# Value sums moved to their heads' rows by DMAs and divided once a sequence, and a third bank taken in turn by scores and turned maxima

### Which function is being tuned?

```python
# x: 16 sequences x 512 positions x 128
xn = layernorm(x)
# attention: 16 heads of 8, causal, with a linear bias in the position
scores = q @ k.T / sqrt(8) + slope[h] * (k_pos - q_pos)
weights = softmax(where(causal, scores, -inf))
y = (weights @ v) laid out as 512 x 128
# routed feed-forward: 32 experts of 64, 8 taken of 2 of 4 groups, and a shared one
out = x + (y @ Wo.T + bo) + sum_e(w_e * down_e(silu(xn @ gate_e) * (xn @ up_e))) + shared(xn)
```

### What was edited?

The values of a head get eight columns of ones behind their eight columns, so that a group's sums come out as eight rows of values and eight rows of the same sum of weights a head. Eight DMAs a group copy these rows from SBUF to SBUF, the sums of weights into divisor_t and the values into heads_t, both laid out by heads over the partitions. Once a sequence VectorE takes the reciprocal of divisor_t and multiplies. The last group is not copied: a matmul with a matrix that picks one row spreads its sums of weights over the partitions, and its heads are projected with rows of Wo spaced alike, onto what the other three groups gave. The bank misc_ps, which took the transposes, takes its turn with the two score banks; the transposed maxima from the third group on are a turn of the same ring. Also, wo and two new constants are loaded late, the masks come by a transfer of their own instead of inside const, and the memset of the values is split in three.

```diff
--- before.py
+++ after.py
@@ -111,10 +110,10 @@
         bo, bq, bk = held("bo", [D, 1]), held("bq", [D, 1]), held("bk", [D, 1])
         wqk_raw = held("wqk_raw", [D, 2, D])
         wqk_hi, wqk_lo = held("wqk_hi", [D, 2, D], F32R), held("wqk_lo", [D, 2, D], F32R)
-        wv, wo, bv = held("wv", [D, D]), held("wo", [D, D]), held("bv", [P, D])
-
-        VALUES = TILES * HEADS * (DH + 1)
-        values = held("values", [P, B, VALUES + 32])
+        wv, bv = held("wv", [D, D]), held("bv", [P, D])
+
+        VALUES = TILES * HEADS * 2 * DH
+        values = held("values", [P, B, VALUES + BLOCK - 2 * DH])
 
         warm = held("warm", [P, 2])
         passing = held("passing", [P, S])
...
@@ -237,15 +241,34 @@
 
         early = [(-1, 0, ("xt", 0)), (XT1, 0, ("xt", 1))] + [(k, 1, ("logits", b)) for b, k in enumerate(LOGITS)] + [(SPREAD_AT, 2, ("wt", 0))]
         MISC = [use for _, _, use in sorted(early)] + [("max", 0), ("ffn", 0)]
-        for n in range(NG):
-            MISC.append(("sums", n - 1) if n else ("ffn", 1))
-            if n + 1 < NG:
-                MISC.append(("max", n + 1))
-            if n and n % GROUPS == 0:
-                MISC += [("heads", n // GROUPS - 1), ("project", n // GROUPS - 1)]
+        MISC += [("ffn", 1), ("max", 1), ("project", 0)]
         projections = [(QK_AT[b][w], w, ("kq"[w], b)) for b in range(B) for w in range(2)] + [(k, 2, ("values", b)) for b, k in enumerate(VALUES_AT)]
         BANK = [use for _, _, use in sorted(projections)] + [("max", r, i) for r in range(NM) for i in range(2)]
-        BANK += [("score", n, p) for n in range(NG) for p in range(NS)]
+
+        RING, LAST = 3, (0, 1, 3, 4)
+        home, displaced, latest = {}, {}, {2: ("max", 1)}
+
+        def give(use, n):
+            home[use], displaced[use], latest[n] = n, latest.get(n), use
+
+        turn = 0
+        for n in range(NG):
+            for p in range(NS):
+                BANK.append(("score", n, p))
+                if n == NG - 1:
+                    give(("score", n, p), LAST[p % len(LAST)])
+                elif n == 0:
+                    give(("score", n, p), p % 2)
+                else:
+                    give(("score", n, p), turn % RING)
+                    turn += 1
+                if (n, p) == (PROJECT_AT, PROJECT_BEHIND):
+                    give(("project", 0), turn % RING)
+                    turn += 1
+                if 0 < n < NG - 1 and p == TURN_BEHIND:
+                    BANK.append(("turn", n + 1))
+                    give(("turn", n + 1), turn % RING)
+                    turn += 1
         misc_use, bank_use = {u: n for n, u in enumerate(MISC)}, {u: n for n, u in enumerate(BANK)}
         MISC_READY = {u: n + 1 for u, n in misc_use.items()}
...
@@ -254,10 +277,22 @@
 
         def bank(*use):
 
-            if use[:2] == ("score", NG - 1):
-                return (score_ps + [quad[:, 2, :], quad[:, 3, :]])[use[2] % 4]
+            if use in home:
+                return (score_ps + [misc_ps[:, :], quad[:, 2, :], quad[:, 3, :]])[home[use]]
             return score_ps[bank_use[use] % 2]
 
+        def maxima_turned(engine, n):
+            if n < 2:
+                engine.wait_ge(misc_full, MISC_READY["max", n])
+            else:
+                engine.wait_ge(score_full, BANK_READY["turn", n])
+
+        def maxima_moved(engine, n):
+            if n < 2:
+                engine.wait_ge(misc_free, MISC_FREE["max", n])
+            else:
+                engine.wait_ge(score_free, BANK_READY["turn", n])
+
         HALF = TILES // 2
 
         def half(h):
...
@@ -266,9 +301,22 @@
 
 
         half_sums_ps = [sums_ps[:, 0:HALF * P], quad[:, 1, 0:HALF * P]]
-        half_turned_ps = [quad[:, 0, h * HALF * P:(h + 1) * HALF * P] for h in range(2)]
-        half_heads_ps = [quad[:, 2 + h, 0:HALF * P] for h in range(2)]
+        half_divisor_ps = [quad[:, 0, 0:HALF * P], misc_ps[:, 0:HALF * P]]
         half_project_ps = [quad[:, 2 + h, HALF * P:] for h in range(2)]
+
+        def place_divisors(engine, n, js, placed):
+
+            b, g = divmod(n, GROUPS)
+            for j in js:
+                to, at = g * BLOCK + j * DH, j * BLOCK + DH
+                engine.dma_start(divisor_t[b][to:to + DH, :], sums_t[n % 2][at:at + DH, :]).then_inc(placed, 16)
+
+        def place_heads(engine, n, js, placed):
+
+            b, g = divmod(n, GROUPS)
+            for j in js:
+                to, at = g * BLOCK + j * DH, j * BLOCK
+                engine.dma_start(heads_t[b][to:to + DH, :], sums_t[n % 2][at:at + DH, :]).then_inc(placed, 16)
 
         def of(b):
             return slice(b * TILES, (b + 1) * TILES)
...
@@ -343,9 +391,21 @@
                 sp.wait_ge(qk_lo_full, 2 * b + 2)
                 for g in range(GROUPS):
                     fill_rows(b * GROUPS + g)
-            for b in range(B - 1):
-                sp.wait_ge(misc_free, MISC_FREE["project", b])
-                sp.dma_start(dram["out"][:, b * TILES:(b + 1) * TILES, :], result[:, :, :]).then_inc(result_out, 16)
+            for n in range(NG - 1):
+                b, g = divmod(n, GROUPS)
+                sp.wait_ge(sums_moved, n + 1)
+                if n == 0:
+
+                    for dst, name in ((wo[:, :], "wo"), (wo_last[:, :], "wo_last"), (pick[:, :], "pick")):
+                        sp.dma_start(dst, dram[name]).then_inc(late_in, 16)
+                if n < NG - 2:
+                    place_divisors(sp, n, range(PER), divisors_placed[n % 2])
+                    place_heads(sp, n, range(PER), heads_placed[n % 2])
+                else:
+                    place_divisors(sp, n, range(0, HALF), divisors_placed[n % 2])
+                    place_heads(sp, n, range(0, HALF), heads_placed[n % 2])
+                    sp.wait_ge(misc_free, MISC_FREE["project", 0])
+                    sp.dma_start(dram["out"][:, 0:TILES, :], result[:, :, :]).then_inc(result_out, 16)
             for h in range(2):
                 tiles, _ = half(h)
                 sp.wait_ge(half_added, h + 1)
...
@@ -388,6 +448,8 @@
             inverse_deviation(0)
             inverse_deviation(1)
             normalise_second()
+            pool.memset(values[:, 0, S:], 1.0).then_inc(zeroed, 1)
+            pool.memset(values[:, 1, :], 1.0).then_inc(zeroed, 1)
 
             for b in range(B):
                 pool.dma_start(kq_rows[R_MAX:, b * GROUPS:(b + 1) * GROUPS, :, :], dram["fixed"]).then_inc(fixed_in, 16)
...
@@ -432,6 +494,9 @@
                 clear_diagonal(n, 2)
                 clear_diagonal(n, 3)
                 k_set_apart(n + 3, [0])
+            pool.wait_ge(sums_moved, NG - 1)
+            place_divisors(pool, NG - 2, range(HALF, PER), last_placed[0])
+            place_heads(pool, NG - 2, range(HALF, PER), last_placed[1])
 
         @block.scalar
         def _(act):
...
@@ -800,42 +860,45 @@
                 dve.wait_ge(max_merged, n + 1)
                 if n:
 
-                    dve.wait_ge(misc_full, MISC_READY["max", n - 1])
+                    maxima_turned(dve, n - 1)
                 hi, lo = max_cols[:, :, 0:PER], max_cols[:, :, PER:2 * PER]
                 V.tensor_copy(hi.bitcast(F32R), out[:, 1:5, :]).then_inc(max_high, 1)
                 dve.wait_ge(max_high, n + 1)
                 V.tensor_tensor(lo, out[:, 1:5, :], hi, ALU.subtract).then_inc(max_split, 1)
 
-            def divide(n):
-                b, g = divmod(n, GROUPS)
-                dve.wait_ge(misc_full, MISC_READY["sums", n])
-                if g == 0 and b:
-
-                    dve.wait_ge(misc_full, MISC_READY["heads", b - 1])
-                turned = misc_ps[:, :].rearrange("p (t h r) -> p t h r", t=TILES, r=32)
-                V.reciprocal(divisor[:, :, :], turned[:, :, :, DH]).then_inc(has_divisor, 1)
-                dve.wait_ge(has_divisor, n + 1)
-                out = heads_out[:, :, g * BLOCK:(g + 1) * BLOCK].rearrange("p t (h d) -> p t h d", d=DH)
-                V.tensor_tensor(out, turned[:, :, :, 0:DH], divisor[:, :, :].unsqueeze(3).to_broadcast([P, TILES, PER, DH]), ALU.mult).then_inc(misc_free, 1)
+            def invert_sums(b):
+
+                groups = GROUPS if b < B - 1 else GROUPS - 1
+                for n in range(2):
+                    dve.wait_ge(divisors_placed[n], (b * GROUPS + groups + 1 - n) // 2 * PER * 16 - (HALF * 16 if b and n == 0 else 0))
+                if b:
+                    dve.wait_ge(last_placed[0], HALF * 16)
+                rows = slice(0, groups * BLOCK)
+                V.reciprocal(divisor_t[b][rows, :], divisor_t[b][rows, :]).then_inc(has_divisor, 1)
+
+            def divide_heads(b):
+                groups = GROUPS if b < B - 1 else GROUPS - 1
+                dve.wait_ge(has_divisor, b + 1)
+                for n in range(2):
+                    dve.wait_ge(heads_placed[n], (b * GROUPS + groups + 1 - n) // 2 * PER * 16 - (HALF * 16 if b and n == 0 else 0))
+                if b:
+                    dve.wait_ge(last_placed[1], HALF * 16)
```

(160 more changed lines are left out.)

23 lines of the change are left out of this document (7 added, 16 removed).

### What did one profiled run look like?

How to read it: one execution, slowest core, us unless ns; L and a number is a source line. 1 busy time by engine, 2 the same in 40 slices (tenths; PEclk the granted TensorE clock), 3 DMA queues, 4 the chain that set the end, 5 groups by cost and what they waited for, 6 DMA issues and landing times.

```text
span 186.1 us, 2683 instructions; the slowest of 8 cores (182.8 to 186.1 us)
## 1 busy us (share of the span) xinstructions
PE 174.6 (94%) x872; PEld 109.1 (59%) x872; DVE 116.4 (63%) x244; ACT 102.0 (55%) x203; POOL 96.8 (52%) x105
## 2 busy tenths in 40 slices
PE   5896999998995999999999999999999999998993
PEld 2375888885861566656554464747474747463542
DVE  1588678799363344637652079888888886885112
ACT  3356755533550211335412087888787876979860
POOL 3249102200227999899999035858585854313000
PEclk9999999999997899999999999999999999999998
DMA  4899900183189778867782000000000001000001
GB/s 122 199 274 324 256 5 4 38 207 93 30 218 225 221 205 212 218 149 221 215 212 56 0 0 0 0 4 0 0 0 4 2 0 56 4 0 0 4 0 58
DMA packets 11798, 17.85 MB, mean 96 GB/s; under 512 B 1992, under 2 KB 5448, under 8 KB 11592
## 3 DMA queue, kind: packets, MB, share of 16 engines
q1 hardware_dynamic: 11688, 16.63, 33.7%
q0 software_dynamic: 96, 1.05, 2.7%
HBM read 13.87 MB, written 0.66 MB: 78 GB/s over the span
## 4 chain that ended last, share of the span: by engine, by line
PE 73%; DVE 6%; ACT 6%; POOL 5%; DMA 5%; issue 3%; SPq 1%; POOLq 0%; ACTq 0%; DVEq 0%
PE sums_ps L1018 16%; PE score_pair L1068 10%; PE quad L1047 10%; PE sums_ps L1095 9%; PE quad L949 4%; PE quad L951 4%; PE quad L950 4%; PE quad L1036 4%; DMA raw<-wt_rows 3%; PE score_pair L1140 3%; POOL passing L370 3%; PE misc_ps L945 2%; DVE hidden L745 2%; ACT hidden L557 2%; DMA wt_rows<-wt 1%
## 5 line engine op out<-in xcount | busy, mean ns | idle before, releaser
L557 ACT ACTIVATE hidden<-score_pair 128x512 f32<-128x512 f32 x76 | 42.7, 598 | 16.7 <-PE score_pair L1068 14.5
L380 POOL TENSOR_TENSOR hidden<-hidden,raw 128x512 f32<-128x512 f32 x32 | 40.4, 1306 | 4.1 <-DMA raw<-wt_rows 3.3
L462 ACT ACTIVATE hidden<-quad 128x512 f32<-128x512 f32 x34 | 20.3, 600 | 39.0 <-PE quad L951 39.0
L745 DVE TENSOR_TENSOR hidden<-quad,hidden 128x512 f32<-128x512 f32 x34 | 23.3, 689 | 26.5 <-PE quad L951 21.8
L1018 PE MATMUL sums_ps<-hidden,wd 128*128 128x512 f32 x68 | 33.6, 618 | 2.3 <-POOL hidden L380 2.3
L790 DVE TENSOR_REDUCE parts<-quad 128x4 f32<-128x1024 f32 x28 | 33.7, 1220 | 3.1 <-PE quad L1047 1.8
L424 POOL TENSOR_SCALAR_AFFINE_SELECT hidden<-hidden 128x512 f32<-128x512 f32 x28 | 17.8, 635 | 26.4 <-ACT hidden L557 26.2
L949 PE MATMUL quad<-xt_hi,gate_up 128*128 128x512 f32 x66 | 31.1, 472 | 0.2 <-DVE hidden L745 0.2
L1068 PE MATMUL score_pair<-gate_up,kq_rows 120*128 120x512 f32 (+1 forms) x76 | 30.3, 442 | 0.4 <-ACT gate_up L565 0.2
L407 POOL TENSOR_TENSOR gate_up<-kq_rows,const 128x512 fp32r<-128x512 f32 x24 | 24.4, 1040 | 6.4 <-PE quad L1036 6.4
L951 PE MATMUL quad<-xt_lo,gate_up 128*128 128x512 f32 x66 | 26.1, 395 | 0.0
(11 more groups left out here) (142 smaller groups left out, 197.9 us busy)
## 6 DMA issues: line engine op xcount, KB each, us to landing
raw<-wt_rows SPq DMA_DIRECT2D x32, 256.0 KB, 4.2
kq_rows<-kq_split SPq DMA_DIRECT2D x24, 128.0 KB, 2.6
wd<-in_wd SPq DMA_DIRECT2D x1, 1088.0 KB, 10.5
kq_rows<-in_fixed POOLq DMA_DIRECT2D x2, 512.0 KB, 6.1
raw<-in_wg SPq DMA_DIRECT2D x3, 256.0 KB, 6.7
raw<-in_wu SPq DMA_DIRECT2D x3, 256.0 KB, 8.5
x_rows<-in_x SPq DMA_DIRECT2D x2, 256.0 KB, 4.6
out<-result SPq DMA_DIRECT2D x1, 256.0 KB, 2.3
```

The lines of the kernel that those rows point to most:

```text
L380: pool.tensor_tensor(slot, slot, spread[:, c % SPREAD_RING, r % CHUNK, :], ALU.mult).then_inc(weighted, 1)
L557: act.activation(weights[kb][:, :, qb * P:(qb + 1) * P], bank("score", n, p).rearrange("p (j q) -> p j q", j=PER), ACT.Exp).then_inc(score ...
L745: V.tensor_tensor(slot, up_ps[k % 2], slot, ALU.mult).then_inc(hidden_full, 1)
```

### What were the times without the change?

| | |
|---|---|
| time, median of 3 | 187.5 us |
| the profiled execution, its own time | 187.79 us |
| its span, slowest core (core 5) | 186.1 us |
| spans of the eight cores | 182.8 to 186.1 us |
| PE (TensorE) busy | 174.6 us, 94% |
| DVE (VectorE) busy | 116.4 us, 63% |
| ACT (ScalarE) busy | 102.0 us, 55% |
| POOL (GpSimd) busy | 96.8 us, 52% |
| PE busy of 10 us, 125 to 135 us | 10.00 |
| DVE, ACT, POOL busy of the same 10 us | 8.65, 8.45, 7.18 |

### What did the forecast say?

TensorE, hardly resting from about 110 to 165 us, was taken as the limit. Terms 3.9 + 0.8 + 0.3 - 1.5 - 1.8 gave 1.7 us less than 187.5; cautious on the third bank, it said 186.2 us, range 184.0 to 188.6.

### Did it help?

Slower: a run takes 2.2% more time than it did.

The changed kernel takes 191.85 us (190.87 to 192.77) where the kernel before takes 187.54 us in the same comparison: 1.022 times as long, with a 95% interval of 1.0172 to 1.0268. It is slower, by about 4.3 us; the interval leaves open whether by more than 2%. The forecast was 186.2 us.

The account below looks back on a forecast made before the run.

Parts of the forecast that it names:

- the third bank: Third score bank, in the groups: should remove some waits for exponentials; with the transposes gone, 0.65 us a period.
- the price of the reciprocal: On VectorE: 4.9 ns an element, from 208 and 247 ns; about 2.7 us over 512 elements, 1.4 over 256.
- the gain in the groups: Six periods on TensorE: transposes gone and third score bank, 3.9 us saved; with the projection's 0.8 us.
- TensorE's clock: TensorE throughout: the prediction has no term for a change of its clock.
- The reciprocal in the middle: Near 150 us, between two sets of maxima: 2.7 us on VectorE, of which 1.5 us reach TensorE.
- the rule of the prediction: Middle reciprocal: VectorE has about 1.2 us of rest a period, so 1.5 of 2.7 us reach TensorE.
- The end: Moved sums of the next to last group to last addition: 10.6 us where 8.8 stood, a loss of 1.8 us.
- 0.8 for the projection: First sequence: turned heads and projection, 0.60 and 1.13 us, shrink to a projection of about 0.9 us, saving 0.8 us.
- The way to slower that the prediction named: Whole kernel: bank and start give nothing, 2.7 us reach TensorE, end loses 2.6 us: 189.4 us; chance of slower 0.25.
- the 0.3 us for a shorter start: Start of the kernel: a smaller fill ahead of the warm-up may give 0.3 us.

Follow-up runs that it names:

- the run without the transfers: The changed kernel without the sixteen rows of transfers of the seventh group, whose heads are left out of the output; 189.52 us, 1.0088 of the kernel before.

### Why was the prediction wrong?

The main cause of the outcome is the reciprocal on VectorE over whole rows of 512 and 256 elements. With every reciprocal replaced by a multiplication of the same tile, and all else of the change kept, the kernel took 185.92 us, 0.9883 of the time before (0.9847 to 0.9920); with them it took 191.85 us, 1.022 of it. So the layout by transfers, the spread sums and the third bank together gain about 2.2 us, and the reciprocals cost about 6.3. Three steps of the prediction failed: the price of the reciprocal, a term that stood at 2.7 and 1.4 us and measured 3.35 and 1.75; the gain in the groups, put at 4.7 us and measured at 2.3; and TensorE's clock, which was put at nothing.

**The size of the reciprocal.** The prediction drew a line through 208 ns for 8 elements and 247 ns for 16. The trace has 3.35 us for 512 and 1.75 for 256: from 16 to 512 elements it is (3346 - 248) / 496 = 6.25 ns an element. The product over 512 elements took 0.69 us, about a fifth. Two points 8 elements apart and 39 ns from each other do not carry a slope over a range sixty times as wide, and this term stood four times in the sum. The Trainium skill, VectorE: DVE Perf Modes, section "First, the fixed hardware budget", says that the reciprocal is an iterated divide with a repeat count of 8. The trace agrees in so far as an element takes several times as long as in the product, 6.25 ns beside about 1.3 (0.69 us over 512); no run here shows the count.

**The reciprocal in the middle.** Forecast was that 1.5 us of it would reach TensorE. It took 1.8 us of the stretch from the sixth to the seventh group's turn of maxima (11.6 us with it, 9.8 without), as TensorE rested 2.4 us for maxima that VectorE had not reduced; on the slowest core the stretch behind it ran at a mean granted clock of 0.86 and took 10.4 us, where a core at 1.00 took 9.1. The clock fell so on four of the eight cores, and on none with this reciprocal taken away. With this reciprocal alone taken away the kernel took 188.93 us, 1.0062 of the time before, a gain of about 3.0 us. The wait was right in kind: a reciprocal longer than VectorE's rest of a period reaches TensorE. The closeness of 1.5 to 1.8 is in part luck, as the rule of the prediction (reciprocal less 1.2 us of rest) gives about 2.1 us with the measured 3.35. The granted clock that fell after it on some cores was left out, and the slowest core sets the time.

**The end.** Forecast was that from the moved sums of the next to last group to the last addition 8.8 us become 10.6. The profile shows 8.8 and 12.7. The way that it would go was right in kind: transfers, the reciprocal over 512, the product, the two halves, the projection. The transfers took 3.07 us against 3.0, though for another reason: the chain runs through SyncE's issue (0.62 us) and one of its transfers (2.35), not through those that GpSimd issues. The three reciprocals came to 6.7 us in the chain against 5.5, and the last projection to 1.24 us against 0.6. It ran at a granted clock of 0.50; at 1.00 it took 0.73 us in the run without the transfers, where it waited for VectorE too. With those three reciprocals alone taken away the end fell to 8.8 us and the time to 187.92 us, equal to before within the measurement (1.0013, 0.9965 to 1.0062).

**The gain in the groups.** Forecast were 0.65 us a period, that is a group, 3.9 in six, and 0.8 for the projection: 4.7 us. A period fell by 0.34 us only, from 9.27 to 8.93, and from the second group's turn of maxima to the moved sums of the next to last the kernel without reciprocals needs 60.5 us where 62.8 stood: 2.3 us. This step failed by half. Start to start on TensorE in one period at a granted clock of 1.00, the transposes took 0.35 us that are gone, and the scores 2.99 us that became about 2.69, so that the third bank did take waits away (from 112 to 148 us the weight loads of the scores waited 2.5 us for ScalarE before and 0.9 us after). But the maxima with their masks grew from 3.46 to about 3.73 us: TensorE now waits for VectorE, and the weight loads of its four transposes of maxima between 112 and 148 us wait 1.8 us for the split maxima (the merged maxima in two parts, which are what is transposed), where before they waited for none. The two instructions of the old division, 0.25 and 0.29 us, are gone from VectorE, yet the merge of the maxima that follows went from 0.16 to 0.50 us. In timelines of VectorE and GpSimd, before:

```profile
127.65 1.22 DVE L790 TENSOR_REDUCE parts<-quad 128x4 f32<-128x1024 f32 x1
128.79 0.25 DVE L816 RECIPROCAL divisor<-misc_ps 128x16 f32<-128x16 f32 x1
129.07 0.29 DVE L819 TENSOR_TENSOR heads_out<-misc_ps,divisor 128x128 f32<-128x128 f32 x1
129.28 0.16 DVE L799 TENSOR_TENSOR parts<-parts 128x8 f32<-128x8 f32 x1
...
128.77 0.64 POOL L424 TENSOR_SCALAR_AFFINE_SELECT hidden<-hidden 128x512 f32<-128x512 f32 x1
```

and after:

```profile
127.05 1.23 DVE L850 TENSOR_REDUCE parts<-quad 128x4 f32<-128x1024 f32 x1
128.31 0.50 DVE L859 TENSOR_TENSOR parts<-parts 128x8 f32<-128x8 f32 x1
...
128.16 0.64 POOL L486 TENSOR_SCALAR_AFFINE_SELECT hidden<-hidden 128x512 f32<-128x512 f32 x1
```

In busy time VectorE won 0.20 us where 0.54 had been taken out, and from the start of the reduction to the end of the merge only 0.03 (1.79 to 1.76 us). In both kernels the merge ends as GpSimd's mask operation ends, 128.80 here and 128.81 for the merge, and so in all four periods, within 0.04 us: the old division lay in time that the merge would have waited for anyway. Before, TensorE came to the transpose 0.46 us after the split maxima were done (129.85 to 130.31 us); after, it is 0.05 (129.23 to 129.28). From one transpose to the next, ScalarE now works until 131.82 us, GpSimd without rest from 131.89 to 137.72, VectorE until 138.14, and TensorE takes the next at 138.20. That this loop holds the period at 8.93 us, and that less work for TensorE alone could not win more, is read from the trace; no run tried it.

**The sum.** On the slowest core, against the forecast: 2.4 us less gain in the groups (2.3 for 4.7), 1.7 us more for the middle reciprocal (3.2 for 1.5, clock included), 2.1 us more at the end (3.9 for 1.8). That is 6.2 us, near the 6.0 between a sum of 1.7 us less and a measured 4.3 us more. The way to slower that the prediction named, with no gain from the bank, the whole middle reciprocal on TensorE and 2.6 us lost at the end, 189.4 us, is nearest to what came, though the loss is larger and the gain is small for another reason: the bank did take waits away. Whether the 0.3 us for a shorter start came stays open. The earliest core ends its start 1.2 to 1.8 us sooner in all five profiles with the change than in the one before, but the cores of one profile lie up to 5 us apart.

### What carries over to other kernels?

What VectorE takes for a reciprocal goes here by the elements of a partition's row (208 ns for 8, 3.35 us for 512) and not by partitions (3.34 us on 64, 3.35 on 128). So a layout that lays the divisors along the row pays for its length, and partitions filled with copies of them, eight of each here, do no work that shortens it: divide where the rows are short, and read the price from a row of like size rather than from two small ones. An operation added to an engine that has rest on average must be laid beside what its next instructions feed; 3.3 us between two reductions stopped TensorE for 2.4 us although VectorE had been busy only 63% of the span before. Work taken off an engine wins only what the next thing on the path does not wait for elsewhere: 0.54 us less for VectorE brought its merge forward by 0.03, as the merge ended with GpSimd's mask operation either way. Transfers that replace transposes can be free, if what follows them is short enough to end before the other path, as it was once the reciprocals were gone.

### What did the runs show of the hardware that was not expected?

- The reciprocal over 512 elements took 3.35 us on 128 partitions, 3.35 on 96 and 3.34 on 64; over 256 elements out of PSUM 1.75 us.
- The merge of the maxima took 0.15 us alone and 0.50 beside a mask operation of GpSimd, and ended with it: at 119.88, 128.81, 137.73 and 146.65 us, the mask operation at 119.86, 128.80, 137.72 and 146.64. Without the middle reciprocal a subtraction begun beside such an operation took 0.63 instead of 0.17 us and ended at 155.30 (the mask operation at 155.27), and the product over 512 elements took 0.99 us beside one; in the changed kernel, with GpSimd at rest, it took 0.68 behind the same reduction. Why VectorE is held up, these runs do not show.
- The same rest of 2.4 us of TensorE was followed by a lower granted clock on four of the eight cores of one execution and not on the other four.
- Transfers of 8 rows of 2 KB within SBUF landed in 1.8 to 1.9 us for the most part, near the 2.0 us of a store of 128 KB.
